# Two half-width passes side by side: the low-rank and delta products on column groups of 64

**Profile.** The page is one execution under the profiler, slowest core; times in us unless marked ns, Lnnn a source line. Parts: engine busy times, 40 slices in busy tenths (PEclk is TensorE's granted clock), DMA queues, the critical chain, the costliest instruction groups (busy, mean ns, idle before and its releaser), DMA issues.

```text
span 1756.7 us, 25373 instructions; the slowest of 8 cores (1748.8 to 1756.7 us)
## 1 busy us (share of the span) xinstructions
PE 1719.7 (98%) x8704; PEld 763.9 (43%) x8704; DVE 986.6 (56%) x1531; ACT 572.7 (33%) x922; POOL 210.8 (12%) x188
## 2 busy tenths in 40 slices
PE   6999999999999999999998999999999999999998
PEld 3444444444444444444444443444444444444443
DVE  4733714516417337146153067877777777777775
ACT  2322223222222222222221145443534353534330
POOL 4000000000000000000011115222222222222000
PEclk9999999999999999999999999999999999999999
DMA  9992002002020020020277730112121212121213
GB/s 181 183 165 61 25 13 72 13 16 82 1 73 25 13 60 24 13 72 13 49 150 143 118 106 25 61 44 92 48 84 54 85 61 85 60 85 52 70 60 114
DMA packets 39390, 120.71 MB, mean 69 GB/s; under 512 B 4448, under 2 KB 12640, under 8 KB 36704
## 3 DMA queue, kind: packets, MB, share of 16 engines
q1 hardware_dynamic: 30048, 83.95, 14.2%
q0 software_dynamic: 9216, 35.14, 12.3%
HBM read 120.65 MB, written 33.55 MB: 88 GB/s over the span
## 4 chain that ended last, share of the span: by engine, by line
PE 95%; DMA 3%; ACT 1%; issue 0%; DVE 0%; POOL 0%; SPq 0%; ACTq 0%; DVEq 0%; POOLq 0%
PE ps L420 26%; PE ps L577 25%; PE ps L529 23%; PE ps L583 13%; PE ps L410 2%; PE ps L562 2%; DMA g<-gout 2%; DMA winT<-w_int 1%; PE ps L388 1%; PE ps L381 1%; PE ps L477 1%; PE ps L481 1%; PE ps L395 0%; PE ps L403 0%; DMA xh<-x 0%
## 5 line engine op out<-in xcount | busy, mean ns | idle before, releaser
L420 PE MATMUL ps<-xnT_s,Wi 128*128 128x512 bf16 x2048 | 457.1, 381 | 0.0
L577 PE MATMUL ps<-xnTB,W_in 128*128 128x512 bf16 x2048 | 453.6, 379 | 3.2 <-ACT gout L906 1.6
L529 PE MATMUL ps<-Wo,h 128*128 128x512 bf16 x2048 | 453.0, 380 | 0.0
L577 PEld LDWEIGHTS ps<-xnTB,W_in 128*128 128x128 bf16 x2048 | 194.6, 98 | 258.0 <-issue 33.0
L420 PEld LDWEIGHTS ps<-xnT_s,Wi 128*128 128x128 bf16 x2048 | 195.9, 98 | 253.9 <-issue 29.1
L529 PEld LDWEIGHTS ps<-Wo,h 128*128 128x128 bf16 x2048 | 198.9, 98 | 234.0 <-issue 3.4
L898 ACT ACTIVATE r<-ps 128x1024 bf16<-128x1024 f32 x128 | 131.1, 1025 | 319.8 <-PE ps L410 175.2
L583 PE MATMUL ps<-W_out,ybf 128*128 128x512 bf16 x1024 | 230.2, 379 | 0.0
L369 POOL COPY hcar<-hb 128x1 f32<-128x1 f32 x112 | 165.9, 1481 | 433.6 <-DVE hb L840 433.6
L728 DVE SCALAR_TENSOR_TENSOR v<-ps,w2r 128x1024 bf16<-128x1024 f32 x128 | 150.8, 1220 | 112.1 <-PE ps L410 112.1
L716 DVE TENSOR_TENSOR h<-r,w1r 128x1024 bf16<-128x1024 bf16 x128 | 87.6, 684 | 191.9 <-ACT r L898 191.8
(11 more groups left out here) (94 smaller groups left out, 845.2 us busy)
## 6 DMA issues: line engine op xcount, KB each, us to landing
xo<-x SPq DMA_DIRECT2D x32, 512.0 KB, 3.8
out<-xo SPq DMA_DIRECT2D x32, 512.0 KB, 2.7
xb<-x SPq DMA_DIRECT2D x28, 512.0 KB, 7.6
Wi<-wi POOLq DMA_DIRECT2D x16, 512.0 KB, 37.8
xnT<-xnT_s SPq DMA_DIRECT2D x8, 1024.0 KB, 7.6
Wo<-wo POOLq DMA_DIRECT2D x16, 512.0 KB, 81.5
g<-gout SPq DMA_DIRECT2D x16, 512.0 KB, 4.2
W_in<-w_in POOLq DMA_DIRECT2D x16, 512.0 KB, 7.7
```

The lines of the kernel that those rows point to most:

```text
L420: mm = pe.matmul(bank(4 * (g % 2) + q), Wi[:, c:c + 128], xnT[:, kc * T:(kc + 1) * T], start=(opens and kc == 0), stop=(kc == KC - 1), ski ...
L529: mm = pe.matmul(bank(4 * half + b), h[:, fc * T + b * 128:fc * T + (b + 1) * 128], Wo[:, (32 * half + fc) * 512:(32 * half + fc + 1) * 51 ...
L577: mm = pe.matmul(bank(4 + j % 3), W_in[:, c:c + 128], xnTB[t % 2][:, kc * T:(kc + 1) * T], start=(kc == 0), stop=(kc == KC - 1))
```

**Timings so far.**

- time, median of 3: 1760.23 us (1759.99 to 1760.84)
- the profiled execution: 1758.33 us, span of its slowest core 1756.7 us
- cores: 1748.8 to 1756.7 us, granted TensorE clock 0.997 to 0.998
- TensorE busy: 1719.7 us (98%)
- VectorE busy: 986.6 us (56%)
- ScalarE busy: 572.7 us (33%)
- GpSimd busy: 210.8 us (12%)
- low matmuls, 128x512: 64, median 379 ns each
- delta matmuls, 128x512: 64, median 379 ns each
- longest waits of TensorE: 11.6 us in 5 for the folding weights' DMA, 11.6 us at the start
- waits of TensorE in the recurrent branch: 1.6 us once for the delta's Abs, 1.5 us once for an xi eviction

**Computes.**

```python
xn = layernorm(x)                                  # [8, 4096, 1024]
# recurrent branch
xi, z = split(xn @ W_in)                           # 2048 + 2048
proj = xi @ W_xp                                   # 129 columns
delta = softplus(proj[..., :1])
B = proj[..., 1:65] @ W_B;  C = proj[..., 65:] @ W_C
a = exp(delta * -exp(A_log))                       # one value per token
h = scan(h_t = a_t * h_{t-1} + (B * xi)_t)
s = ((C * h + D * xi) * silu(z)) @ W_out
# feed-forward branch, 4 experts, top 2, rank 4 each
logits = xn @ Wg.T + bg;  w = top2(softmax(logits))
low = xn @ A.T                                     # 4 experts x 4 ranks = 16 columns
h_e = relu(xn @ Wi.T + low_e @ B_e.T)
g = silu(sum_e w_e * (h_e @ Wo.T))
out = x + s * g
```

**Patch.** The low and the delta passes use 64 weight columns. Even chunks of the width go to array columns 0 to 63 and PSUM partitions 0 to 63, odd chunks to the other half. ScalarE copies the bank to SBUF, and VectorE adds each half to the other in two operations of 64 partitions. The delta's Abs and Relu now read SBUF. The ScalarE work on delta is cut in two: `evict_raw` behind pair 4, and `decay` behind pair 5.

```diff
                 def low(t, bk):
                     for kc in range(KC):
-                        mm = pe.matmul(bank(bk), Apad[:, kc * 128:(kc + 1) * 128], xnT[:, kc * T:(kc + 1) * T],
-                                       start=(kc == 0), stop=(kc == KC - 1))
+                        j = kc % 2
+                        mm = pe.matmul(bank(bk)[64 * j:64 * j + 64, :], Apad[:, kc * 64:(kc + 1) * 64],
+                                       xnT[:, kc * T:(kc + 1) * T], start=(kc < 2), stop=(kc >= KC - 2),
+                                       tile_position=(0, 64 * j), skip_group_check=True)
                     mm.then_inc(s_low, 1)
...
                     for kc in range(KC):
-                        mm = pe.matmul(bank(1), WproD[:, kc * 128:(kc + 1) * 128], xnTB[t % 2][:, kc * T:(kc + 1) * T],
-                                       start=(kc == 0), stop=(kc == KC - 1))
+                        j = kc % 2
+                        mm = pe.matmul(bank(1)[64 * j:64 * j + 64, :], WproD[:, kc * 64:(kc + 1) * 64],
+                                       xnTB[t % 2][:, kc * T:(kc + 1) * T], start=(kc < 2), stop=(kc >= KC - 2),
+                                       tile_position=(0, 64 * j), skip_group_check=True)
                     mm.then_inc(s_dlm, 1)
...
                     elif p == 5 and t + 1 < NT:
                         pe.wait_ge(s_bcr, t + 2)
-                        pe.wait_ge(s_dl, 4 * (t + 1) + 2)
+                        pe.wait_ge(s_dls, 2 * (t + 2))
...
+                def low_sum(t, bk):
+                    dve.wait_ge(s_lp, t + 1)
+                    for j in range(2):
+                        o = 64 - 64 * j
+                        dve.tensor_tensor(lowsb[64 * j:64 * j + 64, :], bank(bk)[o:o + 64, :], lowp[64 * j:64 * j + 64, :],
+                                          op=ALU.add).then_inc(s_lsb, 1)
...
+                def delta_sum(t):
+                    dve.wait_ge(s_dlp, t + 1)
+                    if t > 0:
+                        dve.wait_ge(s_ar, t)
+                    for j in range(2):
+                        o = 64 - 64 * j
+                        dve.tensor_tensor(rl[64 * j:64 * j + 64, :], bank(1)[o:o + 64, :], la[64 * j:64 * j + 64, :],
+                                          op=ALU.add).then_inc(s_dls, 1)
...
+                    if mc == 9 and t + 1 < NT:
+                        delta_sum(t + 1)
...
-                def delta(t):
+                def evict_raw(t):
                     act.wait_ge(s_bcm, t + 1)
                     if t >= 2:
                         act.wait_ge(s_bc, 8 * (t - 1))
                     act.activation(bcr[t % 2][:], bank(0), AF.Identity).then_inc(s_bcr, 1)
+                    act.wait_ge(s_dlm, t + 1)
+                    if t > 0:
+                        act.wait_ge(s_spl, t)
+                    act.activation(la[:], bank(1), AF.Identity).then_inc(s_dlp, 1)
+
+                def decay(t):
+                    act.wait_ge(s_dls, 2 * (t + 1))
                     load_act_set(act, SET_EXP_LN)
-                    act.wait_ge(s_dlm, t + 1)
-                    act.activation(rl[:], bank(1), AF.Relu).then_inc(s_dl, 1)
-                    act.activation(la[:], bank(1), AF.Abs).then_inc(s_dl, 1)
+                    act.activation(la[:], rl[:], AF.Abs).then_inc(s_dl, 1)
+                    act.activation(rl[:], rl[:], AF.Relu).then_inc(s_dl, 1)
                     act.wait_ge(s_dl, 4 * t + 2)
                     act.activation(la[:], la[:], AF.Exp, scale=-1.0).then_inc(s_dl, 1)
...
-                        if p == 4 and t + 1 < NT:
-                            delta(t + 1)
+                        if t + 1 < NT:
+                            if p == 4:
+                                evict_raw(t + 1)
+                            if p == 5:
+                                decay(t + 1)
```

More of the change, by code:

```diff
@@ L54, in build_program @@
     wxp_d = din("w_xp", [128, MC * 129])
-    apad_d = din("a_pad", [128, KC * 128])
+    apad_d = din("a_pad", [128, KC * 64])
     bstk_d = din("b_stk", [128, NG * 128])
@@ L131, in build_program @@
         Bstk = at("Bstk", NG * 128, BF16, r_ba)
-        Apad = at("Apad", KC * 128, BF16, r_ba + 2048)
+        Apad = at("Apad", KC * 64, BF16, r_ba + 2048)
         lowsb = at("lowsb", T, F32, r_low)
+        lowp = at("lowp", T, F32, r_ex + 6144)
         L1 = at("L1", T, BF16, r_l)
@@ L141, in build_program @@
         WproBC = at("WproBC", KC * 128, BF16, r_mx)
-        WproD = at("WproD", KC * 128, BF16, r_mx + 2048)
+        WproD = at("WproD", KC * 64, BF16, r_mx + 2048)
         W_in = at("W_in", 32768, BF16, r_wi)
@@ L189, in build_program @@
         s_low = sem("s_low")
+        s_lp = sem("s_lp")
         s_lsb = sem("s_lsb")
@@ L219, in build_program @@
         s_bcr = sem("s_bcr")
+        s_dlp = sem("s_dlp")
+        s_dls = sem("s_dls")
         s_dl = sem("s_dl")
@@ L387, in low @@
                     for kc in range(KC):
-                        mm = pe.matmul(bank(bk), Apad[:, kc * 128:(kc + 1) * 128], xnT[:, kc * T:(kc + 1) * T],
-                                       start=(kc == 0), stop=(kc == KC - 1))
+                        j = kc % 2
+                        mm = pe.matmul(bank(bk)[64 * j:64 * j + 64, :], Apad[:, kc * 64:(kc + 1) * 64],
+                                       xnT[:, kc * T:(kc + 1) * T], start=(kc < 2), stop=(kc >= KC - 2),
+                                       tile_position=(0, 64 * j), skip_group_check=True)
                     mm.then_inc(s_low, 1)
                 def gates(t, bk):
-                    pe.wait_ge(s_lsb, t + 1)
+                    pe.wait_ge(s_lsb, 2 * (t + 1))
                     for b in range(NB):
@@ L494, in down @@
                             else:
-                                pe.wait_ge(s_lsb, t + 2)
+                                pe.wait_ge(s_lsb, 2 * (t + 2))
                                 pe.wait_ge(s_gc, 15 * (t + 1) + 1)
@@ L552, in bc @@
                             pe.wait_ge(s_wbc, 16)
-                            pe.wait_ge(s_dl, 2)
+                            pe.wait_ge(s_dls, 2)
                     elif p == 5 and t + 1 < NT:
                         pe.wait_ge(s_bcr, t + 2)
-                        pe.wait_ge(s_dl, 4 * (t + 1) + 2)
+                        pe.wait_ge(s_dls, 2 * (t + 2))
                     if 8 * t + p > 0:
@@ L702, in masked @@
                         dve.wait_ge(s_tile, 9 * t)
-                    dve.wait_ge(s_lsb, t + 1)
+                    dve.wait_ge(s_lsb, 2 * (t + 1))
                     for i, dst in enumerate((L1, LD)):
@@ L751, in _ @@
                 dve.wait_ge(s_zero, 2)
+                low_sum(0, 4)
                 gate(0, 5)
@@ L769, in _ @@
                         norm(nxt + 3)
+                        low_sum(t + 1, 4)
                         gate(t + 1, 5)
@@ L776, in _ @@
                     dve.tensor_copy(WproBC[:, kc * 128:(kc + 1) * 128], pf[:, 1:129]).then_inc(s_fcp, 1)
-                    dve.tensor_copy(WproD[:, kc * 128:(kc + 1) * 128], pf[:, 0:1].broadcast_to([128, 128])
+                    dve.tensor_copy(WproD[:, kc * 64:(kc + 1) * 64], pf[:, 0:1].broadcast_to([128, 64])
                                     ).then_inc(s_fcp, 1)
@@ L798, in unit @@
                                       ).then_inc(s_ox, 1)
+                def delta_sum(t):
[6 more added lines that the diff above has]
+                                          op=ALU.add).then_inc(s_dls, 1)
+                delta_sum(0)
                 for n in range(N + 2):
@@ L873, in evict_low @@
                     if t > 0:
-                        act.wait_ge(s_l, 2 * t)
-                    act.activation(lowsb[:], bank(bk), AF.Identity).then_inc(s_lsb, 1)
+                        act.wait_ge(s_lsb, 2 * t)
+                    act.activation(lowp[:], bank(bk), AF.Identity).then_inc(s_lp, 1)
                 def exps(t):
@@ L960, in _ @@
                     else:
+                        evict_raw(0)
                         act.wait_ge(s_nac, 2)
-                        delta(0)
+                        decay(0)
                     gunits(t, 1)
@@ L1023 @@
     a_cols[:, 16:16 + NE] = Wg.T
-    a_pad = c(a_cols.reshape(KC, 128, 128).transpose(1, 0, 2)).reshape(128, -1)
+    a_pad = c(a_cols[:, :64].reshape(KC, 128, 64).transpose(1, 0, 2)).reshape(128, -1)
     bg = c(np.tile(np.asarray(L0_ffn_bg, f32).reshape(1, NE), (128, 1)))
```

**Effect.** The kernel now needs 0.63% more time.

The changed kernel is slower: 1770.66 to 1771.97 us, against 1759.08 to 1760.84 us before. The ratio is 1.0063, 95% interval [1.0044, 1.0083], about 11 us.

A forecast was written before the change was run, and what follows sets the result against it. The prediction took TensorE, busy for 98% of the span, to set the end. From 1760.2 us it took 10.9 for shorter passes, added 13.6 for stalls and 0.3 for the DMA wait: about 1763.2 us, range 1755 to 1768.

The forecast's parts named there:

- the pairs run side by side: In each split pass, matmuls on two column groups overlap: four pairs in about 0.97 us against 1.72, giving back about 0.75 us.
- the fourteen passes that the forecast counted in full: Seven low passes of the later tiles (5.3 us), delta passes of tile 0 (0.75 us) and of six others (4.6 us).
- the low sums are hidden: Behind each later low pass, 16 matmuls (3.45 us) before the gates cover one ScalarE copy and two VectorE adds, about 2.3 us.

**Why the prediction missed, though it had the cause.**

The forecast was 1763.2 us, with a range up to 1768 us. The kernel took about 1771 us, 0.63% more than before.

**The main cause, which the prediction had.** The decay chain of ScalarE went from behind pair 4 to behind pair 5. It holds ScalarE for 7.4 to 8.0 us, and the evictions of the next pair stand behind it. Behind pair 4 TensorE had both raw passes (3.45 us) to do meanwhile; behind pair 5 it has not, so its fourth xz pass finds no free PSUM bank. The prediction put this stall at 1.7 us in each of six tiles and 5.1 us in tile 0. The trace shows waits of 5.01 us in tile 0, 1.84 us in five tiles and 2.12 us in the last, 16.3 us in all. With this move alone and full-width passes the kernel took 1776.65 to 1778.37 us, 1.0092 times the time before, with the same 16.3 us. With the chain cut in two pieces behind pairs 5 and 6, all else as changed, it took 0.9984 times the time before, and the waits of tiles 1 to 6 were gone.

**The step that failed: the granted clock was left out of the sum.** The prediction priced each wait as its own length. On the slowest core the waits of 2.59 and 5.01 us in tile 0 were each followed by matmuls at 1.2 GHz instead of 2.4: the windows show a granted clock of 0.55 and 0.50 for 3.8 and 4.4 us. On this core tile 0 took 88.61 us instead of 81.06. Of these 7.55 us, 3.46 are the longer xi wait, 0.97 the longer wait for the sum, 0.65 come back from the pass, and 3.8 are left. The matmuls at half clock account for them: 32 took 8.70 us from start to start instead of 6.92, eight took 3.50 instead of 1.73, four 0.97 instead of 0.54, which is 4.0 us. On the other cores the whole is 5.6 to 7.8 us: 5.6 to 5.9 on the four where the wait of 2.59 us was not followed by half clock, and 6.6 or more where it was. This is the largest missing term.

**That the pairs run side by side held; the size was off.** The prediction gave 0.75 us for each split pass. It is 0.65 us: the eight matmuls hold TensorE for 0.99 us, and the full-width pass ahead of them for 1.81 us instead of 1.72. That makes the fourteen passes that the forecast counted in full worth 1.4 us less.

**The gain of the delta passes stood only because the chain had moved.** The prediction took 0.75 us from each delta pass of the steady tiles. With the chain moved such a gain was there: a tile took 93.49 us with the full-width pass and 92.85 with the split one. The prediction did not say that in the old place nothing was to be had: with the delta pass alone split, TensorE waited 0.51 us for an xi eviction and the ratio was 0.9999. The Trainium skill, TensorEngine Tiling (Array Packing), section PSUM Bottleneck, says that tiling makes TensorE quicker but not the emptying of PSUM, which may then be the limit. The trace agrees in that the 0.65 us became a wait of 0.51 us for an eviction; what held the eviction up was the decay chain ahead of it on ScalarE.

**Smaller terms, all one way.** Between starts, the stall costs 2.0 us in each of five tiles and 2.3 in the last, where 1.7 was forecast: about 2 us in six. The prediction took the chain's 7.37 us from tile 0 for every tile. In its old place it took 7.41 us in tile 1; behind pair 5 it took 7.71 us in tile 1 and 7.98 in tile 6. The wait for the delta's sum in tile 0 is 2.59 us; the forecast came to about 2.2 us. For a longer wait for the folding weights' DMA the prediction named 0.7 us, but its sum has only 0.3. The feed-forward tiles bring 4.5 us and the first delta pass 0.65 us, yet the first xz pass starts only 3.0 us earlier on the slowest core (3.1 by the median of the cores), so about 2.1 us are lost ahead of it, 1.8 more than summed. On the slowest cores the waits for this DMA grew from 11.6 to 13.9 us, and the wait of the first xz pass for a ScalarE eviction from 1.6 to 2.2. This term is the least sure, as the cores of one execution lie 7 to 8 us apart at this point. With the half clock and the 1.4 us of the passes these make 3.8 + 2.1 + 0.4 + 1.8 + 1.4 = 9.5 us. In the profiled executions the spans of the slowest cores lie 12.7 us apart, 9.7 more than forecast; by the times of all the executions compared the loss is 11 us, 8 more than forecast.

**That the low sums are hidden held.** With the low pass alone changed the kernel took 0.9973 times the time before, 1755.85 to 1757.35 us; the gates started 1.1 us after the sum was ready.

**What to carry to other kernels.**

When an engine that empties rotating buffers also runs a long chain, compare the chain's unbroken length with the work that the producer can do before it needs a buffer. Moving the chain by one slot can cost more than the change that asked for the move; cutting it in two pieces that each fit removes the stall even if it adds work. Before shortening a pass, ask whether the chain beside it has slack: here it had none (a tile took 91.53 us with the shorter pass and 91.52 without), and the saving turned into a wait. And a stall of some microseconds on TensorE may cost more than its length: here about 4 us of half clock came behind 7.6 us of waits in tile 0.

**What the runs showed of the hardware.**

- Two passes on column groups of 64 run side by side: eight matmuls of 128x512 hold TensorE for 0.99 us instead of 1.72, and the pass ahead of them is 0.09 us longer.
- One weight load of 64 columns took 110 ns in this kernel, one of 128 columns 98 ns (medians of 64). The Trainium skill, TensorE: Matmul & The Clock Gate, section LDWEIGHTS (loading the stationary operand), says that a load's time goes with its columns; the trace does not agree for these loads.
- After waits of up to 1.84 us in the recurrent branch TensorE went on at full clock. After longer ones it depended on the core: at half clock after 2.12 us on three of eight cores, after 2.59 us on four of eight (six of eight in the kernel with the chain cut in two), after 2.78 and 5.01 us on all eight. One wait of 2.21 us was followed by full clock and one of 1.99 us by half. What decides between cores with the same wait stays open.
- The GpSimd add of 128x512 took 1.26 us in tile 0 and 1.49 us in tile 1 of the changed kernel, and that lengthened a chain which TensorE waits for. The cause of the difference was not tested.
- A VectorE add of 64 partitions by 512 takes as long as one of 128 (two of them 1.41 us, one full-width add 0.69 us): two half adds cost as much as two whole ones.
- Cutting the chain added two table loads of 1.28 us in each tile, and the kernel was 14 us faster for it.
